# Re-ordering the transfers of the start: layer 1's first weight pieces, the stores of chunks 2 and 3, and the run length of the partner loads

## The edit

The first weight piece of layer 1 (700 KB) is loaded by ScalarE's queue behind chunk 0's partners, no longer ahead of the rounding of layer 0's weights; the second piece (600 KB), which stood behind chunk 0's partners, is loaded by SyncE's queue behind chunk 5's. Their splits move from units 1 and 2 to unit 3 (chunk 1's last) and to unit 9 (chunk 7's). SyncE loads chunk 0's `x_own`, ScalarE its partners. ScalarE stores chunk 2 behind its rounding of unit 0 and chunk 3 behind unit 2, where SyncE stored both. The partner loads are described in runs of 1024 bytes, one tile each, where one run took all tiles of the transfer (4096, 3072 or 7168 bytes). Chunk 1's last unit gets its low half ahead of the products of chunk 2.

```diff
@@ -140,13 +140,16 @@
 
 
 EARLY_PIECES = 2
-
-
-LO_FIRST = (END_UNIT[0] - 1,)
+STORED_BY_ACT = {0: 2, 2: 3}
+SECOND_PIECE_CHUNKS = (5, 7)
+
+
+LO_FIRST = (END_UNIT[0] - 1, END_UNIT[1] - 1)
 
 
 SPLIT_BEHIND = {FIRST_UNIT[PASS_OF[1, 0]] - 1 + n: FIRST_PIECE[1] + n for n in range(EARLY_PIECES, LAYER_PIECES)}
-SPLIT_BEHIND |= {1 + n: FIRST_PIECE[1] + n for n in range(EARLY_PIECES)}
+SPLIT_BEHIND[FIRST_UNIT[PASS_OF[0, SECOND_PIECE_CHUNKS[1]]]] = FIRST_PIECE[1] + 1
+SPLIT_BEHIND[END_UNIT[1] - 1] = FIRST_PIECE[1]
 W2_PASSES = [PASS_OF[1, CHUNKS - LAYER_PIECES + n] for n in range(LAYER_PIECES)]
 SPLIT_BEHIND |= {FIRST_UNIT[p] + 2: FIRST_PIECE[2] + n for n, p in enumerate(W2_PASSES)}
 
@@ -281,22 +284,43 @@
             engine.dma_start(mirror[0:PAIR_ROWS, first:first + count], w0_mirror[:, first:first + count]
                              ).then_inc(mirror_loaded[n], 16)
 
-        def load_pairs(engine, c):
-            slot, p = c % PAIR_SLOTS, PASS_OF[0, c]
+        def wait_rows(engine, c):
             if c >= PAIR_SLOTS:
 
                 engine.wait_ge(products_made, END_UNIT[PASS_OF[0, c - PAIR_SLOTS]])
             engine.wait_ge(x_stored[c], 16 * (2 if c else GATHERS))
+
+        def load_own(engine, c):
+            slot = c % PAIR_SLOTS
             engine.dma_start(x_own[slot][0:PAIR_ROWS],
                          x_rows[c, 0:FIELDS, :].unsqueeze(1).to_broadcast([FIELDS, TURNS, CHUNK])
                          ).then_inc(pairs_loaded[slot][0], 16)
-            for part, (start, count) in enumerate(units_of(p)):
+
+        def load_partners(engine, c, parts):
+            slot, p = c % PAIR_SLOTS, PASS_OF[0, c]
+            for part in parts:
+                start, count = units_of(p)[part]
 
                 first = x_rows[c, start:start + count, :]
                 partners = bass.AP(tensor=first.tensor, offset=first.offset,
-                                   ap=[[CHUNK, FIELDS], [PARTNER_TILES * CHUNK, TURNS], [1, count * CHUNK]])
-                engine.dma_start(pairs[slot][0:PAIR_ROWS, start:start + count].rearrange("p i s -> p (i s)"), partners
+                                   ap=[[CHUNK, FIELDS], [PARTNER_TILES * CHUNK, TURNS], [CHUNK, count], [1, CHUNK]])
+                engine.dma_start(pairs[slot][0:PAIR_ROWS, start:start + count], partners
                              ).then_inc(pairs_loaded[slot][part], 16)
+
+        def load_pairs(engine, c):
+            wait_rows(engine, c)
+            load_own(engine, c)
+            load_partners(engine, c, range(len(units_of(PASS_OF[0, c]))))
+
+        def store_rows(engine, c, first, count, row):
+            rows = x_rows[c, row:row + count * GATHER_FIELDS, :].rearrange("f (b d) -> (f b) d", d=DIM)
+            engine.dma_start(rows.rearrange("(q r) d -> r q d", r=GATHER),
+                             gathered[0:GATHER, c, first:first + count]).then_inc(x_stored[c], 16)
+
+        def store_x(engine, c):
+            engine.wait_ge(gathered_chunk[c], 16 * GATHERS)
+            store_rows(engine, c, 0, GATHERS, 0)
+            store_rows(engine, c, 0, REPEATED_GATHERS, FIELDS)
 
         def turned(p):
             return mix[p % BANK_SLOTS][0:HIDDEN, :, 0:CHUNK]
@@ -311,30 +335,18 @@
 
         @block.sync
         def _(sp):
-            def store_x(c):
-
-
-                def store(first, count, row):
-                    rows = x_rows[c, row:row + count * GATHER_FIELDS, :].rearrange("f (b d) -> (f b) d", d=DIM)
-                    sp.dma_start(rows.rearrange("(q r) d -> r q d", r=GATHER),
-                                 gathered[0:GATHER, c, first:first + count]).then_inc(x_stored[c], 16)
-
-                if c > 0:
-                    sp.wait_ge(gathered_chunk[c], 16 * GATHERS)
-                    store(0, GATHERS, 0)
-                    store(0, REPEATED_GATHERS, FIELDS)
-                    return
+            def store_first():
                 for q in range(GATHERS):
                     sp.wait_ge(gathered_first[q], 16)
                     if q < REPEATED_GATHERS:
 
-                        first = x_rows[c, q * GATHER_FIELDS, :]
+                        first = x_rows[0, q * GATHER_FIELDS, :]
                         rows = bass.AP(tensor=first.tensor, offset=first.offset,
                                        ap=[[DIM, GATHER], [FIELDS * CHUNK, 2], [1, DIM]])
-                        sp.dma_start(rows, gathered[0:GATHER, c, q:q + 1].to_broadcast([GATHER, 2, DIM])
-                                     ).then_inc(x_stored[c], 16)
+                        sp.dma_start(rows, gathered[0:GATHER, 0, q:q + 1].to_broadcast([GATHER, 2, DIM])
+                                     ).then_inc(x_stored[0], 16)
                     else:
-                        store(q, 1, q * GATHER_FIELDS)
+                        store_rows(sp, 0, q, 1, q * GATHER_FIELDS)
 
             def load_hidden(g, grid, part):
                 p, slot = GRID_PASSES[g], g % GRID_SLOTS
@@ -376,14 +388,16 @@
 
             sp.dma_start(all_ids[0:GATHER], ids).then_inc(ids_loaded, 16)
             load_mirror(sp, W0_PIECES - 1)
-            store_x(0)
-            store_x(1)
-            load_pairs(sp, 1)
-            store_x(2)
-            for c in range(2, CHUNKS):
-                if c + 1 < CHUNKS:
-                    store_x(c + 1)
+            store_first()
+            wait_rows(sp, 0)
+            load_own(sp, 0)
+            store_x(sp, 1)
+            for c in range(1, CHUNKS):
+                if max(STORED_BY_ACT.values()) < c + 1 < CHUNKS:
+                    store_x(sp, c + 1)
                 load_pairs(sp, c)
+                if c == SECOND_PIECE_CHUNKS[0]:
+                    load_raw(sp, FIRST_PIECE[1] + 1)
             load_fields(0, 0, 0, UNIT, 0)
             wait_stored(0)
             load_hidden(0, 0, 0)
@@ -513,14 +527,15 @@
                     load_mirror(act, n)
             for tile, source in [(ident[:], identity), (bias[0:HIDDEN], biases), (top1_bias[:], b_top1)]:
                 act.dma_start(tile, source).then_inc(small_loaded, 16)
-            load_raw(act, FIRST_PIECE[1])
             for n in range(W0_PIECES):
                 split_hi(n)
-            load_pairs(act, 0)
-            for n in range(1, EARLY_PIECES):
-                load_raw(act, FIRST_PIECE[1] + n)
+            wait_rows(act, 0)
+            load_partners(act, 0, range(len(units_of(0))))
+            load_raw(act, FIRST_PIECE[1])
             for k in range(len(UNITS)):
                 make_hi(k)
+                if k in STORED_BY_ACT:
+                    store_x(act, STORED_BY_ACT[k])
                 p, n = UNITS[k][0], k - FIRST_UNIT[UNITS[k][0]]
                 if PASSES[p][0] == 1 and n in (1, 2):
                     sum_layer0(PASSES[p][1], n - 1)
@@ -630,7 +645,8 @@
             for k in range(len(UNITS)):
                 if k in LO_FIRST:
                     make_lo(k)
-                    split_lo(SPLIT_BEHIND[k])
+                    if k in SPLIT_BEHIND:
+                        split_lo(SPLIT_BEHIND[k])
                 if k + 1 < len(UNITS):
                     make_products(k + 1)
                 if k not in LO_FIRST:
```

## The computation

```python
e = jnp.stack([tbl_0[ids[:, 0]], ..., tbl_38[ids[:, 38]]], axis=1)      # (512, 39, 32)
hidden = x = e
for i in range(3):                                                      # 200 outputs each
    z = jnp.einsum('bmd,bnd->bmnd', x, hidden).reshape(B, -1, D)
    cur = jnp.einsum('bcd,co->bod', z, Ws[i]) + bs[i][None, :, None]
    cur = jax.nn.relu(cur)
    if i != 2:
        hidden, direct = (cur[:, :100, :], cur[:, 100:, :])
    else:
        direct = cur
        hidden = cur
    finals.append(direct)
z = jnp.sum(jnp.concatenate(finals, axis=1), axis=-1)
...
h = jnp.concatenate([z, dense_ctx], axis=1)
h = jnp.maximum(h @ W_top1 + b_top1, 0.0)
h = jnp.maximum(h @ W_top2 + b_top2, 0.0)
y = h @ W_top3
```

## The kernel as it stood

| what | value |
|---|---|
| time, median of 3 runs | 389.54 us (388.86 to 390.92) |
| the profiled execution | 389.12 us; span of its slowest core 387.3 us (other cores 381.8 to 387.1) |
| busy share of the span | TensorE 90%, VectorE 88%, ScalarE 60%, GpSimd 7% |
| TensorE's first matmul | starts at 24.95 us |
| granted clock of TensorE, 40 to 45 us | 0.51 of full speed (0.81 from 45 to 50 us, 1.00 from 50 us to 100 us) |
| chain of waits | from 96.24 us on almost only matmuls of L687 |
| VectorE's waits for `pairs`, up to 105 us | 18.3 us, 7 times |
| TensorE's waits for `z_lo`, up to 105 us | 11.3 us, 8 times, the longest 6.6 us |

### One profiled run, no edit

The page is one execution under the profiler, slowest core; times in us unless marked ns, Lnnn a source line. Parts: engine busy times, 40 slices in busy tenths (PEclk is TensorE's granted clock), DMA queues, the critical chain, the costliest instruction groups (busy, mean ns, idle before and its releaser), DMA issues.

```text
span 387.3 us, 6023 instructions; the slowest of 8 cores (381.8 to 387.3 us)
## 1 busy us (share of the span) xinstructions
PE 349.0 (90%) x2359; PEld 344.4 (89%) x2359; DVE 340.7 (88%) x228; ACT 232.3 (60%) x639; POOL 28.4 (7%) x29
## 2 busy tenths in 40 slices
PE   0046699898999999999999999999999999999997
PEld 0046689897999999999999999999999999999997
DVE  1265788899999999999999999999999999999952
ACT  1133455493758495858685747476666666766652
POOL 4888000000000000000000000000000000000000
PEclk9999699999999999999999999999999999999999
DMA  6485769997749685858575474899282828360000
GB/s 191 88 238 139 230 193 260 274 260 245 171 117 233 180 203 145 224 158 201 160 187 169 125 181 112 214 212 255 61 248 56 227 67 216 97 186 2 0 2 0
DMA packets 24022, 63.21 MB, mean 163 GB/s; under 512 B 7337, under 2 KB 12877, under 8 KB 23891
## 3 DMA queue, kind: packets, MB, share of 16 engines
q1 hardware_dynamic: 20001, 57.49, 55.5%
q10 hardware_dynamic: 3226, 5.03, 4.5%
q0 software_dynamic: 768, 0.32, 0.7%
HBM read 60.66 MB, written 2.17 MB: 162 GB/s over the span
## 4 chain that ended last, share of the span: by engine, by line
PE 75%; DMA 12%; DVE 6%; SPq 3%; issue 2%; POOL 2%; ACT 0%; ACTq 0%
PE mix L687 70%; DMA x_rows<-gathered 7%; DMA hidden<-hidden_rows 3%; DVE z_lo L617 3%; DVE z L611 2%; PE mix L727 2%; POOL gathered L431 2%; SPq L298 1%; SPq L290 1%; DVE w_split L578 1%; DMA all_ids<-ids 1%; SPq L319 1%; PE mix L706 1%; DMA gathered<-table,table_rows 1%; PE mix L740 0%
## 5 line engine op out<-in xcount | busy, mean ns | idle before, releaser
L687 PE MATMUL mix<-w_split,z_hi 126*128 126x400 f32 (+2 forms) x1094 | 220.4, 351 | 25.0 <-ACT z_hi L453 25.0
L687 PEld LDWEIGHTS mix<-w_split,z_hi 126*128 126x128 f32 (+2 forms) x1094 | 197.0, 191 | 25.0 <-issue 24.9
L453 ACT ACTIVATE z_hi<-z 126x1792 fp32r<-126x1792 f32 (+5 forms) x91 | 136.9, 1505 | 97.6 <-DVE z L611 97.6
L617 DVE TENSOR_TENSOR z_lo<-z,z_hi 126x1792 fp32r<-126x1792 f32 (+5 forms) x91 | 161.4, 1775 | 0.1
L611 DVE TENSOR_TENSOR z<-fields,hidden 126x1792 f32<-126x1792 f32 (+3 forms) x81 | 145.1, 1791 | 7.4 <-PE mix L687 5.2
L687 PEld LDWEIGHTS mix<-w_split,z_lo 126*128 126x128 f32 (+2 forms) x1094 | 135.8, 193 | 15.1 <-DVE z_lo L617 14.9
L687 PE MATMUL mix<-w_split,z_lo 126*128 126x200 f32 (+2 forms) x1094 | 137.7, 276 | 11.3 <-DVE z_lo L617 11.3
L504 ACT ACTIVATE mix<-mix,bias 100x32 f32<-100x32 f32 x176 | 45.5, 261 | 0.0
L504 ACT ACTIVATION_READ_ACCUMULATOR mix<-mix,bias 100x1 f32 x176 | 37.1, 211 | 0.0
L460 ACT ACTIVATE copied<-mix 128x400 f32<-128x400 f32 x23 | 11.6, 505 | 36.6 <-PE mix L687 24.5
L611 DVE TENSOR_TENSOR z<-pairs,x_own 117x1792 f32<-117x1792 f32 (+2 forms) x10 | 16.6, 1657 | 18.3 <-DMA pairs<-x_rows 18.3
(11 more groups left out here) (33 smaller groups left out, 33.4 us busy)
## 6 DMA issues: line engine op xcount, KB each, us to landing
fields<-x_rows SPq DMA_DIRECT2D x16, 882.0 KB
fields<-x_rows SPq DMA_DIRECT2D x16, 756.0 KB
fields<-x_rows SPq DMA_DIRECT2D x16, 640.0 KB, 12.1
pairs<-x_rows SPq DMA_DIRECT2D x6, 819.0 KB
hidden<-hidden_rows SPq DMA_DIRECT2D x16, 252.0 KB
w_raw<-w SPq DMA_DIRECT2D x3, 700.0 KB, 13.8
hidden<-hidden_rows SPq DMA_DIRECT2D x16, 128.0 KB, 10.2
w_raw<-w SPq DMA_DIRECT2D x3, 600.0 KB, 14.3
```

What stands on the lines that cost most here:

```text
L453: act.activation(z_hi[k % Z_SLOTS][area(k)], z[k % Z_SLOTS][area(k)], ACT.Copy).then_inc(hi_made, 1)
L617: dve.tensor_tensor(z_lo[k % Z_SLOTS][area(k)], z[k % Z_SLOTS][area(k)], z_hi[k % Z_SLOTS][area(k)].bitcast(F32), ALU.subtract).then_inc(l ...
L687: mm = pe.matmul(place[:, b, 0:len(halves) * MIX], part[k % Z_SLOTS][rows, i, P * b:P * (b + 1)], w[layer][rows, halves[0]:halves[-1] + 1, ...
```

## Timing with the edit

The edit cost 1.2% of the run time.

The changed kernel is slower: a median of 394.03 us against 390.69 us, a ratio of 1.0117 with a 95% interval of 1.0097 to 1.0137, or about 4.5 us. The ratio is taken over executions in which both halves of the chip ran at their usual clock, and the two medians also hold slower ones. The profiled execution of the changed kernel took 394.5 us; the slowest cores, 3 and 7, have spans of 392.7 us, where they had 387.1 and 387.3 us.

What follows compares the result with a forecast made beforehand. TensorE, busy 90% of the span, was taken as the bound. Hole (4.6 us), clock (about 1.5 us) and chunk 0's start gave about 7 us; less 2 to 2.5 us, about 4.7 us remained: 384.8 us, range 380.5 to 389.5 us.

Steps and rivals of the forecast that it cites:

- early idle time of TensorE sets the end: TensorE runs almost alone from 96 us on, so the end moves by what it is idle or slow before that.
- chunk 2's partners come 4 to 5 us earlier: Chunk 2's partner loads, with its store sent earlier from another queue, would arrive 4 to 5 us earlier, about at 34.5 us.
- the hole of 6.65 us: TensorE's idle time ahead of chunk 1's last low half; forecast to shrink to about 2 us, a gain of 4.6 us.
- the slow matmuls regain 1.5 us of clock: Matmuls behind TensorE's largest hole, at half the clock (14 in 4.30 us, later 2.80 us), would regain about 1.5 us.
- chunk 0 starts 0.5 to 1 us earlier: At the start, chunk 0 may begin 0.5 to 1 us earlier because two queues share its issues.
- the second weight piece gives back 2 to 2.5 us: Ahead of layer 1's first products, 600 KB before `hidden` in SyncE's queue would cost 2 to 2.5 us.
- the strongest way to the other side: Partner loads in 1024-byte runs: seven times the packets, 1 to 2 us longer to arrive, 392 us; slower overall had 0.14.

## Looking back

### Why the prediction was wrong

The main cause of the 1.17% is two placements, each shown by a run. First, chunk 3's store was put behind ScalarE's rounding of unit 2, which needs chunk 1's partners: with that store moved one unit forward alone the ratio fell from 1.0117 to 1.0066 (391.25 us against 388.83 us). Second, layer 1's second weight piece, loaded and split late: with it put back alone the ratio was 1.0072 (392.12 us), and put late in the otherwise unchanged kernel it gave 1.0054 (391.67 us against 388.87 us). With both undone 1.0034 is left (390.52 us).

**That early idle time of TensorE sets the end: right.** Core 7 began layer 1's second unit at 79.81 us and not at 74.45 us, 5.36 us later, and its span grew by 5.4 us: 2.7 us of it TensorE's idle time, 2.7 us the same matmuls taking longer (351.7 us busy against 349.0 us).

**That chunk 2's partners come 4 to 5 us earlier and the hole of 6.65 us shrinks to 2 us: wrong, and the first step that failed.** The loads of chunk 2 did go out 2.4 us earlier on core 7, and its products had no wait. But the prediction followed one chunk and took its neighbours to stay where they were. It also had chunk 2's partners share the transfer engines with the second weight piece, which they did not: in the kernel before that piece had landed near 26.5 us on core 7 (issued at 16.81 us, 9.7 us to landing), ahead of the 30.60 us at which chunk 2's loads were issued, and with the piece moved away alone chunk 2's products came only 0.6 us earlier (38.3 to 37.7 us). The products of chunk 1 moved from a median of 28.6 to 30.8 us, with a wait of 6.78 us on core 7, so chunk 2 gained only 0.7 us (38.3 to 37.6 us). Chunk 3's products came at 44.8 and not at 42.9 us. On core 7 the chain is plain: products of chunk 1 at 33.60 us, chunk 3's store issued at 34.86 us, its load at 40.71 us, its products at 49.58 us after a wait of 7.24 us. With the store moved one unit forward, its issue, the load and the products of chunk 3 came at 24.93, 30.94 and 41.86 us. The hole of 6.65 us ahead of TensorE's low half did not shrink, it moved: TensorE idled 6.66 us ahead of chunk 2's low half, because chunk 3's products, first in VectorE's order, had to wait. The diff had this dependency in its one line `{0: 2, 2: 3}`, unit 2 being chunk 1's first; the prediction did not ask what unit 2 waits for.

**That the slow matmuls regain 1.5 us of clock: wrong, the sign turned.** TensorE idled 4.97 us ahead of chunk 1 and 6.66 us ahead of chunk 2's low half. Behind the first hole it took 3.03 us for 8 matmuls that take 1.64 us warm, behind the second 3.31 us for 14 that take 1.71 us warm, then 4.21 us for 14 that take 2.79 us. The granted clock on this core was 0.50 from 55 to 60 us: the lower of its two levels, 1.2 of 2.4 GHz. The Trainium skill, "TensorE: Matmul & The Clock Gate", section "HAM oscillation — how this bites in real kernels", describes this for waits on transfers between blocks of matmuls: the wait throttles the clock, and the next block starts cold. By that rule, the trace agrees: each of the two long holes was followed by matmuls at about half speed. Over the whole execution the same 2359 matmuls kept TensorE busy 3.3 us longer on the median core (351.8 us against 348.5 us), more than the 1.5 us that were to be regained. The slow matmuls reached VectorE too: on core 7, between chunk 3 and layer 1, it waited 1.91 us for sums of TensorE that ScalarE copies, and in the kernel before not at all.

**That chunk 0 starts 0.5 to 1 us earlier: right in direction, too small.** TensorE's first matmul came at a median of 21.3 us and not 24.2 us. It was worth nothing in the end, since chunk 1, 2.2 us later than before, left TensorE idle instead. In every run with this start chunk 1 was late (29.7 to 32.0 us), also with SyncE's stores and with the long runs described; neither of those makes it so.

**That the second weight piece gives back 2 to 2.5 us: a term that was sized too small, and by a path that the traces do not show.** The transfer was priced but not the split, whose 1.40 us on VectorE moved from a place ahead of a wait to one where VectorE is never idle; it lengthened the step between layer 1's first two units from 4.37 to 5.67 us on core 7. The transfer was to delay `hidden` ahead of layer 1's first products, but these waited for it for a median of 0.5 us, and 1.2 us before. What grew were VectorE's waits for the partners of the chunks between chunk 3 and layer 1: a median of 0.9 us in the kernel before, 2.2 us after the change, 4.0 us with the piece alone moved late, and none with it put back in the changed kernel. The median step from chunk 3 to layer 1 grew by 3.0 us with the piece moved alone; it shrank by 2.1 us when the piece was put back in the changed kernel, and by 1.1 us when it was put back with chunk 3's store moved forward as well. The step also grows when chunk 3 itself comes earlier, so these are bounds and not one cost: the transfer's size stays open between about 1 and 3 us, which holds the 2 to 2.5 us of the prediction. What its removal from the early stretch bought (chunk 3 earlier by 1.5 us when moved alone) was less than transfer and split together. The Trainium skill, "DMA: Bandwidth & Descriptors", section "Issuing engines are not separate DMA queues", says that transfers started by ScalarE, SyncE or GpSimd run on the same 16 engines and interleave. The traces agree: chunk 1's load stands in SyncE's queue behind its store, and with the piece put back in ScalarE's queue it went out later, at a median of 24.7 us and not 23.8 us.

**That the strongest way to the other side is the run length: wrong in mechanism, though its 392 us was near.** The number of packets is 24022 in both kernels and the same in each size class, and with the long runs described again the kernel was no faster (395.03 us, ratio 1.0161, interval 1.011 to 1.0212). The strongest rival was the chain through ScalarE's order, which the prediction never named.

**What stays open.** With both placements undone the kernel is 0.34% slower than before (0.08 to 0.6%), and chunk 1's products start at 32.0 us where they started at 28.6 us. By chunk 3 the delay is made up (42.3 us against 42.9 us), and TensorE is no longer idle than before (35.3 us against 35.6 us on the median core); it is busy 2.2 us longer, and it has at least two early holes of over 1.5 us on every core, where it had one. The rest of the change is in it: chunk 0's loads in two queues and earlier (13.00 us and not 14.18 us on core 7), the first weight piece behind them, chunk 1's low half first. In every run with this start chunk 1's load is issued at a median of 23.0 to 24.7 us, and at 19.9 us in the kernel before, so the delay lies ahead of that load. On core 7 chunk 1's last gather took 4.94 us to land and not 2.49 us, while the loads of chunk 0, now issued from 13.0 us on, were under way. That these loads, or the 700 KB of the first weight piece behind them, slow chunk 1's gather and store is argued; no run takes it apart.

### What to carry to other kernels

When an engine's program also issues transfers, each issue inherits every wait ahead of it: read a placement such as "behind unit 2" as "behind the arrival of whatever unit 2 needs", and put a store behind the last work whose inputs are surely there. Price a move at both ends, with the arithmetic that travels along with a transfer, by whether its engine idles there. Where a queue feeds a row of chunks, write down the expected issue time of every chunk, not of the one with the largest hole; the hole moves to a neighbour.

### What the runs showed of the hardware

Describing a contiguous run of 7168 bytes as seven of 1024 left no trace: 24022 packets, 5,540 of them from 512 bytes to 2 KB, before, after and with the long runs described again. A chunk's store is 65 KB in two transfers. On core 7, in SyncE's queue and behind chunk loads there, it took 4.67 us to arrive in the kernel before (from 25.9 us, the transfer engines busy for 0.75 of the time) and 6.89 us in the changed one (from 43.0 us, 0.71); chunk 3's store in ScalarE's queue took 5.49 us (from 35.2 us, 0.59). These rows show no gain from a queue of its own.
